# Issuing a tile's LayerNorm apply one tile earlier on ScalarE, in a retention and mixture-of-experts layer on 8 cores

## The edit

The apply of a tile moves from the function that processes the tile to the one that loads it and takes its statistics, which the loop calls for the next tile before it processes this one. This is done for prefix and own tiles. The third LayerNorm of an own tile writes its result into ks_bf in place of xln_bf.

```diff
@@ pre_A(pt)
-        return ln_stats(xa, xr, buf, f"pre{pt}")
+        st = ln_stats(xa, xr, buf, f"pre{pt}")
+        ln_apply(xln_bf[:, buf, :], f"xln{buf}", xa, xr, st[0], st[1], st[2], f"pre{pt}")
+        return st
@@ pre_B(pt, st)
-        ln_apply(xln_bf[:, buf, :], f"xln{buf}", xa, xr, rstd, nmr, rres, f"pre{pt}")
@@ own_A(t)
-        return ln_stats(xa, xr, buf, f"o{t}")
+        st = ln_stats(xa, xr, buf, f"o{t}")
+        ln_apply(xln_bf[:, buf, :], f"xln{buf}", xa, xr, st[0], st[1], st[2], f"o{t}")
+        return st
@@ own_B(t, st)
-        ln_apply(xln_bf[:, buf, :], f"xln{buf}", xa, xr, rstd, nmr, rres, f"o{t}")
...
-        ln_apply(xln_bf[:, buf, :], f"xln{buf}", xa, xr, rstd3, nmr3, rres3, f"o{t}l3")
-        transpose8(xln_bf[:, buf, :], f"xln{buf}",
+        ln_apply(ks_bf[:, :], "ks_bf", xa, xr, rstd3, nmr3, rres3, f"o{t}l3")
+        transpose8(ks_bf[:, :], "ks_bf",
```

## What the kernel has to compute

```python
x = x + layernorm(attn(layernorm(x)))      # retention: 16 heads of 64, decay gamma_h
x = x + layernorm(ffn(layernorm(x)))       # 16 experts, top 2, and a shared expert

def attn(x):                               # x is 2 x 8192 x 1024
    q, k, v = rope(x @ wq.T), rope(x @ wk.T), x @ wv.T
    r = einsum('bhsd,bhtd->bhst', q, k) / sqrt(64) * gamma ** (s - t) * causal
    out = einsum('bhst,bhtd->bhsd', r, v)
    return out * silu(x @ wg.T) @ wo.T
```

## Where the time went without the edit

| | before |
|---|---|
| median of 3 runs | 4624.41 us |
| lowest and highest run | 4620.69 and 4843.28 us |
| the profiled execution | 4625.2 us |
| its span, slowest core | 4623.6 us |
| PE busy | 2781.1 us (60%) |
| DVE busy | 1637.8 us (35%) |
| ACT busy | 440.6 us (10%) |

### One profiled run, no edit

One profiled execution on the slowest core, in us unless ns is written; L12 is line 12 of the kernel. 1 busy time (PEld: TensorE's weight loads), 2 busy tenths in 40 slices (PEclk: granted clock), 3 DMA queues, 4 the chain that ended last, 5 costly groups with the idle time before them and its releaser, 6 DMA issues.

```text
span 4623.6 us, 37281 instructions; the slowest of 8 cores (4602.0 to 4623.6 us)
## 1 busy us (share of the span) xinstructions
PE 2781.1 (60%) x13084; PEld 1257.9 (27%) x13084; DVE 1637.8 (35%) x3649; ACT 440.6 (10%) x662; POOL 94.8 (2%) x120
## 2 busy tenths in 40 slices
PE   0034455545544434434444440899999979999996
PEld 0012222222222212212212220344444424344442
DVE  0035555555553333333333335222222242222224
ACT  0000000000001010110110110101101110101101
POOL 0000000000000000000000000000000000000000
PEclk9986666666666666666666665999999989999998
DMA  9410010000000000000000000833534532534532
GB/s 117 82 33 23 23 32 23 23 28 23 23 19 10 10 18 9 9 19 9 10 10 18 10 9 2 131 49 61 91 55 73 91 100 46 98 51 71 91 52 72
DMA packets 155194, 199.55 MB, mean 43 GB/s; under 512 B 46690, under 2 KB 120434, under 8 KB 154690
## 3 DMA queue, kind: packets, MB, share of 16 engines
q0 software_dynamic: 94384, 123.81, 17.7%
q1 hardware_dynamic: 60626, 73.36, 5.5%
HBM read 293.65 MB, written 27.30 MB: 69 GB/s over the span
## 4 chain that ended last, share of the span: by engine, by line
PE 53%; DVE 24%; issue 8%; DMA 7%; ACT 4%; SPq 2%; DVEq 1%; another core or an unknown queue 0%; ACTq 0%; POOL 0%; POOLq 0%
PE pA L377 8%; PE pB L377 7%; PE pS L922 5%; PE pA L922 3%; PE pB L922 3%; PE pKT L922 3%; PE pT L922 3%; PE pO L922 3%; PE pQT L922 3%; PE pQT L972 2%; PE pKT L972 2%; PE pO L972 2%; PE pT L972 2%; ACT xln_bf L356 2%; DVE R_all L431 2%
## 5 line engine op out<-in xcount | busy, mean ns | idle before, releaser
L362 PE MATMUL pT<-ident,xln_bf 128*128 128x128 bf16 x640 | 80.9, 306 | 704.7 <-ACT xln_bf L356 702.4
L377 PE MATMUL pA<-wkT,xlnfm 128*128 128x512 bf16 x512 | 278.7, 544 | 114.4 <-DVE q_tm L406 68.7
L922 PE MATMUL pA<-Xln_fm,wr 128*128 128x512 bf16 x576 | 236.7, 411 | 98.0 <-DVE cb_bf L906 86.0
L946 DVE TENSOR_TENSOR hcm<-h1s,cb_bf 128x1024 bf16<-128x1024 bf16 x128 | 88.6, 693 | 554.7 <-PE pS L922 335.2
L377 PE MATMUL pB<-wkT,xlnfm 128*128 128x512 bf16 x512 | 274.0, 535 | 0.0
L922 PE MATMUL pS<-Xln_fm,wr 128*128 128x512 bf16 x1152 | 260.4, 379 | 0.8 <-DMA wr<-We 0.8
L362 PEld LDWEIGHTS pT<-ident,xln_bf 128*128 128x128 bf16 x640 | 61.9, 137 | 720.8 <-issue 720.8
L972 PE MATMUL pQT<-wr,h 128*128 128x512 bf16 x576 | 224.7, 390 | 19.9 <-DVE xres L1018 19.9
L972 PE MATMUL pO<-wr,h 128*128 128x512 bf16 x576 | 223.2, 388 | 21.3 <-DVE xres L1018 20.7
L922 PE MATMUL pB<-Xln_fm,wr 128*128 128x512 bf16 x576 | 235.7, 409 | 0.0
L972 PE MATMUL pKT<-wr,h 128*128 128x512 bf16 x576 | 224.4, 390 | 0.0
(11 more groups left out here) (206 smaller groups left out, 4057.5 us busy)
## 6 DMA issues: line engine op xcount, KB each, us to landing
wr<-We POOLq DMA_DIRECT2D x96, 1024.0 KB, 13.5
xtile<-x_pre SPq DMA_DIRECT2D x48, 512.0 KB, 3.8
wr<-ws POOLq DMA_DIRECT2D x12, 1024.0 KB, 14.4
xtile<-x_own SPq DMA_DIRECT2D x16, 512.0 KB, 3.7
xscr<-xtile SPq DMA_DIRECT2D x16, 512.0 KB, 2.6
xres<-xscr SPq DMA_DIRECT2D x16, 512.0 KB, 3.3
out<-xres SPq DMA_DIRECT2D x16, 512.0 KB, 2.6
wq_bf<-wq POOLq DMA_DIRECT2D x1, 2048.0 KB, 24.0
```

The lines of the kernel that those rows point to most:

```text
L362: return eng.transpose(pbank[:, ch, :], src_sb[:, ch * 128:(ch + 1) * 128], ident[:, :])
L377: return eng.matmul(pb[:, :], xf_ap[:, ch * 128:(ch + 1) * 128], wT[wname][:, ch, half * 512:(half + 1) * 512], start=(ch == 0), stop=(ch ...
L922: return eng.matmul(pb[:, :], wsrc[:, s1, ch, ich * 128:(ich + 1) * 128], Xln2_fm[:, ch, tok0 + th * 512:tok0 + (th + 1) * 512], start=(ch ...
L946: return eng.tensor_tensor(hcm[:, :], h1s[:, :], cb_bf[:, :], ALU.mult)
```

## Forecast, written ahead of the run

The prediction took neither engine as full in prefix and own tiles: each tile is one serial round. From 4624 us, 123 us off for earlier copies and 19 us back for TensorE's clock gave 4520 us, range 4485 to 4562.

## Measured

New time over old: 0.9665, so faster.

| | before | after |
|---|---|---|
| median of 10 runs | 4650.06 us | 4575.55 us |
| lowest run | 4620.47 us | 4469.54 us |
| the profiled execution | 4625.2 us | 4469.54 us |
| its span, slowest core | 4623.6 us | 4468.0 us |

The ratio is 0.9665, 95% interval [0.9615, 0.9716]: faster by 3.4%. The times are then 4620 to 4628 us before, with one of 4672 us, and 4470 to 4482 us after. The one of 4672 us counts in the ratio; without it the gain is 4622 to 4476 us, 3.2%. The two profiled spans differ by 155.6 us, and what follows accounts for these.

A forecast was written before the change was run, and what follows sets the result against it.

The forecast's parts named there:

- the direction: Whole kernel: faster by over 2% at chance 0.70, within 2% at 0.28, slower at 0.02.
- the mechanism: Prefix and own tiles: apply a round early, transposes run under the statistics, copy directly follows the last statistics instruction.
- earlier copies: VectorE's copies of the transposes: 1.9 us sooner in 48 prefix rounds, 2.0 us in 16 own rounds, 123 us.
- the step on TensorE's clock: First projection: transposes standing apart may delay the clock's rise; 0.3 us a round, 19 us in all given back.
- the second projection would run at half clock: Prefix rounds, strongest way to slower: ends about 4 us later, net 3 us on 48 rounds, 4765 us; slower 0.02.
- The milder form: Whole first projection at half clock every round: leaves 1.0 us gained a round, 4560 us; no separate chance given.
- my own 14: First projection: full clock reached only after 14 of its 16 matmuls; each more at half clock costs 0.21 us.

## Looking back

### Why the prediction was right, and where a step was wrong

**Main cause.** VectorE no longer waits for the transposes ahead of its copy of the normalised tile. That wait was 128.4 us in 64 rounds and is 2.3 us. ScalarE takes its instructions in order, and the apply of a tile stood behind the square root of the next tile; once it was issued a round earlier, the eight transposes could run under the next tile's statistics. In the kernel before:

```profile
1029.43 0.29 ACT L342 ACTIVATE stat<-stat,epscol 128x1 f32<-128x1 f32 x1 [21.06 <-DVE stat L338]
```

ScalarE had sat idle for 21.06 us, with this tile's statistics done in the round before, until the next tile's square root was released at 1029.43; this tile's apply came right behind it, at 1029.63. The Trainium skill, TensorE: Matmul & The Clock Gate, section Architectural detail: the array is 16× 32×32, not 1× 128×128, says that ScalarE and VectorE are strict first-in, first-out; the trace agrees, by these two starts.

**Right: the direction and the mechanism.** The forecast was 123 us from earlier copies, 1.9 us in a prefix round and 2.0 us in an own round. The wait itself fell by 126.1 us, and copies that nothing holds back start closer behind the instruction before them, 129.6 us in all. Per copy it was 2.07 us in a prefix round: the copy starts 0.10 us behind the start of the last statistics instruction, where I had taken 0.24. When the apply was issued early but the transposes were held until the statistics were done, the wait came back to 92.7 us and the kernel took 0.9918 of the time before (4587 us). So of the 126.1 us, 35.7 belong to the apply and 90.4 to the transposes that it frees.

**Wrong: the step on TensorE's clock.** I gave 19 us back, on the ground that the transposes just ahead of the projection might have helped its clock rise, and that they would now stand apart. Nothing was given back. VectorE's waits ahead of the rotary work, which end with the projections, fell from 488.2 us (272.3 + 24.7 in the prefix, 191.2 in the own rounds) to 480.5 us:

```profile
  PE pB L377: 272.3, 44
  PE pS L377: 24.7, 4
...
  PE pB L377: 191.2, 32
```

These two figures are from two different cores; on one and the same core they fell by 9 to 18 us. The granted clock rose from 0.68 to 0.72 in the prefix. Of the 768 matmuls of the first projections in the prefix 510 ran at half clock before (0.63 us long, against 0.38 at full clock) and 493 after, where 0.3 us a round would have been 1.4 more in each. With the transposes held next to the projection, these waits were 294.6 us in the prefix and 201.0 us in the own rounds, no less than with them apart (293.0 and 187.5). So the 1.0 us of transposes next to the projection had not made it faster. A filled gap did: with 32 more transposes a round in TensorE's 4.06 us of idle time, the first projection ran wholly at full clock in 37 of 48 prefix rounds, the waits fell from 293.0 to 199.7 us there, and the kernel took 4391 us instead of 4476. With 8 matmuls in their place it took 4386 us.

**The sum.** The forecast was 4520 us, 123 us off and 19 us back, with 4485 to 4562 us as the range. The kernel took 4470 to 4482 us, just under the low end; the median of all ten runs, 4575.55 us, lies above the high end. A gain of 104 us was forecast and one of 146 us came (4622 to 4476). In the two spans of the profiles, 155.6 us apart, 127.5 us lie ahead of the copies after the first (forecast 123), 7.7 us are less waiting ahead of the rotary work (forecast 19 more), and 6.7 us are less waiting of VectorE for TensorE elsewhere: 3.8 ahead of the state update, 2.9 ahead of the copies of v in the own rounds. The start gave 2.9 us and the tail, whose instructions did not change, 11.4 us; other waits took 0.6 us back. The term that missed by most is the clock's, by its sign.

**The other ways.** I had also feared that the second projection would run at half clock, at 4765 us (3 us on each of 48 rounds, which adds up to 4768 from 4624). That did not happen: in the second projection of a prefix round of the changed kernel, from 1024.10 to 1029.20, the granted clock was 0.98. The milder form, the whole first projection at half clock in every round, did not happen either: some 10 of its 16 matmuls ran so. I had read 14 of 16 for the kernel before from one prefix round, but over the 48 rounds it was 510 of 768, some 11 of 16. By my own 14, only two were left to lose, 0.4 us and not the 0.9 that the 4560 us took. The new target of the third LayerNorm did nothing by itself: alone it gave a ratio of 1.0007.

What stays open is what sets the moment at which the clock rises in a given round. It shows most in the own rounds: with the transposes held back each of their copies came 0.52 us sooner than before the change, and the 15 rounds still took 1323.0 to 1323.3 us on every core, as before, while in the changed kernel they took 1274.3 to 1287.9 us. By the slowest core an own round gained 2.35 us and a prefix round 2.21 us.

### What to carry to other kernels

Where an engine takes its instructions in order, look at what the program places between an instruction and its consumer: here a next tile's square root ahead of this tile's apply cost a wait on the critical path in every round, though neither instruction was long. When a producer moves a round earlier, count also what it frees: of the wait that went away, the transposes that could be hidden were 90.4 us and the apply itself 35.7 us. A clock effect should be taken from runs with the activity changed and not guessed from what stands next to what; an idle gap of TensorE ahead of the first matmuls of a round can be worth filling, as in the prefix rounds, where the filler ended 0.64 us ahead of them; where 4.38 us of idle time followed it, it brought nothing.

### What the hardware showed that was not expected

- Work whose result nobody reads made the kernel faster: 2048 more transposes took it from about 4476 to about 4391 us, since they kept TensorE busy up to the projection, which then started at a granted clock of 1.00 instead of 0.50 in most prefix rounds.
- Transposes and matmuls did this alike: 4390 to 4393 us and 4385 to 4387 us.
- The same filler did nothing that shows where several microseconds of idle time followed it: the waits ahead of the rotary work of the own rounds were 178.7 to 187.5 us over the cores without it and 180.9 to 186.2 us with it, against 293.0 and 199.7 us in the prefix.
- Less waiting at one place did not always make a round shorter: with the transposes held back VectorE waited 8.3 us less ahead of its copies in the own rounds (32.8 to 24.5 us), and 9.8 us more ahead of the rotary work (191.2 to 201.0 us), so that these rounds took 1323 us as before.
- Cores that run the same instructions differed in the unchanged tail by up to 15.6 us in one execution (1926.4 and 1910.8 us), a tenth of the effect that was measured.
